# Graph attention layer on one core: GpSimd issues the adjacency's loads with a conversion to bf16, and DVE takes over the division and the residual add

**Trace summary.** One profiled execution on the slowest core, in us unless ns is written; L12 is line 12 of the kernel. 1 busy time (PEld: TensorE's weight loads), 2 busy tenths in 40 slices (PEclk: granted clock), 3 DMA queues, 4 the chain that ended last, 5 costly groups with the idle time before them and its releaser, 6 DMA issues.

```text
span 466.7 us, 9333 instructions
## 1 busy us (share of the span) xinstructions
PE 439.7 (94%) x3812; PEld 394.4 (85%) x3812; DVE 422.0 (90%) x480; ACT 392.2 (84%) x262; POOL 304.5 (65%) x173
## 2 busy tenths in 40 slices
PE   5987997999999999989999999999999999999994
PEld 5975876999999988878999998988999999889883
DVE  4966999999999999999999999999999999999601
ACT  2936878999999999999999999999999999999600
POOL 0000053347999999998889876777777776669825
PEclk9999899999999999999999999999999999999998
DMA  8991459999999999999999999999999999998971
GB/s 247 404 421 60 82 76 316 270 268 282 277 262 276 280 264 289 260 249 261 285 271 298 263 272 250 266 309 275 280 282 292 270 286 266 270 223 158 181 157 56
DMA packets 164650, 117.33 MB, mean 251 GB/s; under 512 B 147840, under 2 KB 160512, under 8 KB 160512
## 3 DMA queue, kind: packets, MB, share of 16 engines
q1 hardware_dynamic: 163920, 116.67, 97.7%
q10 hardware_dynamic: 688, 0.07, 0.1%
HBM read 75.83 MB, written 4.19 MB: 171 GB/s over the span
## 4 chain that ended last, share of the span: by engine, by line
SPq 47%; DVE 14%; issue 12%; PE 10%; DMA 9%; ACT 6%; POOL 2%; POOLq 0%; DVEq 0%; ACTq 0%
SPq L237 30%; SPq L245 10%; DMA out_dram<-o_sb 5%; DVE e L489 4%; DMA eT<-rows 4%; DVE mask L482 3%; SPq L222 3%; DVE eT L534 2%; SPq L227 2%; ACT e L385 2%; SPq L251 1%; ACT rows L398 1%; DVE h_lo L579 1%; PE ps L660 1%; PE ps L647 1%
## 5 line engine op out<-in xcount | busy, mean ns | idle before, releaser
L311 POOL TENSOR_SCALAR o_sb<-y,mv,rstd 128x256 f32<-128x256 f32 x32 | 117.8, 3681 | 49.7 <-DMA out_dram<-o_sb 45.5
L377 ACT ACTIVATE e<-e,s_col 128x4096 f32<-128x4096 f32 x32 | 118.8, 3714 | 22.8 <-DVE nmax L489 19.7
L306 POOL TENSOR_TENSOR rstd<-veps,powers 128x1 f32<-128x1 f32 x32 | 119.2, 3725 | 24.1 <-DVE veps L545 24.1
L489 DVE CUSTOM_DVE_ANT_0 e<-mask,nd_row 128x4096 f32<-128x4096 bf16 x30 | 133.6, 4453 | 1.0
L722 PE MATMUL ps<-h_hi,eT 128*128 128x256 f16 x560 | 124.0, 272 | 8.5 <-DMA eT<-rows 8.2
L734 PE MATMUL ps<-h_hi,eT 128*128 128x256 f16 x464 | 126.5, 273 | 0.0
L735 PE MATMUL ps<-h_lo,eT 128*128 128x256 f16 x464 | 126.5, 273 | 0.0
L736 PE MATMUL ps<-h_hi,eT 128*128 128x256 f16 x464 | 126.5, 273 | 0.0
L723 PE MATMUL ps<-h_lo,eT 128*128 128x256 f16 x560 | 124.0, 272 | 0.0
L385 ACT ACTIVATE e<-e,ebias 128x4096 f32<-128x4096 f32 x32 | 118.6, 3705 | 0.2 <-DVE ebias L513 0.2
L525 DVE TENSOR_TENSOR rows<-e,rows 128x2048 f16<-128x2048 f32 x33 | 75.6, 2291 | 3.8 <-ACT rows L398 3.8
(11 more groups left out here) (73 smaller groups left out, 406.9 us busy)
## 6 DMA issues: line engine op xcount, KB each, us to landing
e<-in_adj_dram SPq DMA_DIRECT2D x32, 2048.0 KB, 9.1
eT<-in_x_dram SPq DMA_DIRECT2D x8, 512.0 KB, 8.9
xr<-in_x_dram SPq DMA_DIRECT2D x32, 128.0 KB, 8.4
out_dram<-o_sb SPq DMA_DIRECT2D x32, 128.0 KB, 8.5
eT<-rows SPq DMA_TRANSPOSE x66, 5.3
w_sb<-in_L_gnn_W_dram SPq DMA_DIRECT2D x1, 256.0 KB, 3.6
ident<-in_identity_dram ACTq DMA_DIRECT2D x1, 64.0 KB, 6.2
eT<-nd_row SPq DMA_TRANSPOSE x4, 4.8
```

Source lines behind the costliest of these rows:

```text
L306: nc.gpsimd.tensor_tensor(rstd[:, r:r + 1], veps[:, r:r + 1], powers[:, 1:2], ALU.pow).then_inc(rstd_done, 1)
L311: nc.gpsimd.tensor_scalar(o_sb[:, t % 2, :], y[:, r, :], mv[:, r, 0:1], rstd[:, r:r + 1], ALU.subtract, ALU.mult).then_inc(norm_done, 1)
L377: nc.scalar.activation(w, w, ACT.Prelu, bias=s_col[:, t:t + 1], scale=-1.0, alpha=ALPHA).then_inc(prelu_done, 1)
L489: nc.vector.tensor_tensor_reduce(out=e32[:, t % NS, :], in0=mask[:], in1=nd_row[:], scale=1.0, scalar=3e38, op0=ALU.add, op1=ALU.min, accu ...
```

**Old kernel.**

| what | value |
|---|---|
| time, median of 3 runs | 468.86 us (467.22 to 469.13) |
| the profiled execution: its own time, its span | 468.51 us, 466.7 us |
| PE matmul, weight load busy | 439.7 us (94%), 394.4 us (85%) |
| DVE busy | 422.0 us (90%) |
| ACT busy | 392.2 us (84%) |
| GpSimd (POOL) busy | 304.5 us (65%) |
| packets of the one hardware queue that carries loads, stores and transposes, share of 16 engines' span | 97.7% |
| mean granted TensorE clock | 0.992 of full speed |

**Task.**

```python
# x 4096x256 fp32, adj 4096x4096 int32 of 0 and 1, W 256x256, a1 and a2 256
h = x @ W.T
src = h @ a1
dst = h @ a2
e = leaky_relu(src[:, None] + dst[None, :], negative_slope=0.2)
e = where(adj == 0, -9e15, e)
attention = softmax(e, axis=1)
y = x + attention @ h
out = (y - mean(y)) / sqrt(var(y) + 1e-5)      # over the 256 columns
```

**Modification.** Each adjacency load moves from SP's queue to GpSimd, which issues it as a converting DMA (int32 in HBM to bf16 in SBUF) into a new ring of three bf16 tiles, `edges`. The mask is computed in place there, from bf16 instead of int32, and masked_nd writes the fp32 tile, whose ring shrinks from four to three; the wait for its last readers moves from the load to masked_nd. Beside this, ACT's `scaled` and GpSimd's `add_x` are gone: DVE's `sum_x` computes accumulator x reciprocal + x in one operation, in the place between exp_bias and low_flipped, and `moments` follows one tile sooner. PE waits for sum_x where it waited for ACT. GpSimd normalises one tile sooner.

```diff
--- before.py
+++ after.py
@@ -30,7 +30,9 @@
     TP = 2
     NP = NT // TP
     RC = 3
-    NS = 4
+    NS = 3
+    NM = 4
+    NB = 3
     NA = 2
     NY = 4
     NE = 3
@@ -70,7 +72,7 @@
         e32 = sb("e32", [P, NS, N], fp32)
         rows = sb("rows", [P, 4, DC], fp16)
         eT = sb("eT", [P, 2 * NE, N], fp16)
-        mask = sb("mask", [P, N], bf16)
+        edges = sb("edges", [P, NB, N], bf16)
         h_hi = sb("h_hi", [P, NT, F], fp16)
         h_lo = sb("h_lo", [P, NT, F], fp16)
         nd_row = sb("nd_row", [P, N], fp32)
@@ -121,11 +123,11 @@
         sigma1 = sb("sigma1", [1, 1], fp32)
         ones = sb("ones", [1, P], fp32)
         sigma = sb("sigma", [P, 1], fp32)
-        d_terms = e32[:, 3, :].rearrange("p (t f) -> p t f", f=F)
+        d_terms = e32[:, 1, :].rearrange("p (t f) -> p t f", f=F)
         sq_dve = e32[:, 2, :].rearrange("p (g t f) -> p g t f", t=HG, f=F)
         sq_act = h_lo[:].rearrange("p t f -> p (t f)").bitcast(fp32).rearrange("p (g t f) -> p g t f", t=HG, f=F)
 
-        nmax = sb("nmax", [P, NS], fp32)
+        nmax = sb("nmax", [P, NM], fp32)
         nmax4 = sb("nmax4", [P, 2, 4], fp32)
         eb_neg = sb("eb_neg", [P, 2], fp32)
         ebias = sb("ebias", [P, 2], fp32)
@@ -177,7 +179,7 @@
         hhi_done = sem("hhi_done")
         hlo_done = sem("hlo_done")
 
-        adj_in = [sem(f"adj_in{r}") for r in range(NS)]
+        adj_in = [sem(f"adj_in{r}") for r in range(NB)]
         mask_done = sem("mask_done")
         piece_done = sem("piece_done")
         v_done = sem("v_done")
@@ -196,7 +198,6 @@
         dsum_done = sem("dsum_done")
         rden_done = sem("rden_done")
         xr_in = [sem(f"xr_in{r}") for r in range(2)]
-        scaled_done = sem("scaled_done")
         y_done = sem("y_done")
         stats_done = sem("stats_done")
         mv_done = sem("mv_done")
@@ -213,13 +214,6 @@
             for g in range(NG):
                 ts = slice(g * HG, (g + 1) * HG)
                 sp.dma_start(x_sb[:, ts, :], x_v[:, ts, :]).then_inc(x_in[g], 16)
-
-            def load(t):
-                r = t % NS
-                if t >= NS:
-                    sp.wait_ge(lo_done, turns_to(t - NS))
-                    sp.wait_ge(flip_done, flips_to(t - NS))
-                sp.dma_start(e32[:, r, :].bitcast(i32), adj_v[t]).then_inc(adj_in[r], 16)
 
             def load_x(t):
                 if t >= 2:
@@ -250,19 +244,11 @@
                 sp.wait_ge(norm_done, t + 1)
                 sp.dma_start(out_v[t], o_sb[:, t % 2, :]).then_inc(stored[t % 2], 16)
 
-            load(0)
-            load(1)
             load_x(0)
             load_x(1)
-            sp.wait_ge(xsq_dve_done, NG - SA)
-            load(2)
-            sp.wait_ge(dcol_done, NG)
-            load(3)
             for t in range(NT):
                 turn_hi(t)
                 turn_lo(t)
-                if t + NS < NT:
-                    load(t + NS)
                 if t >= 5:
                     store(t - 5)
                 if t >= 2 and t - 1 < NT:
@@ -281,24 +267,27 @@
             nc.gpsimd.memset(powers[:, 2:3], 0.5).then_inc(consts, 1)
             pool.wait_ge(consts, 4)
 
+            def load(t):
+                r = t % NB
+                if t >= NB:
+                    pool.wait_ge(v_done, t - NB + 1)
+                nc.gpsimd.dma_start(edges[:, r, :], adj_v[t]).then_inc(adj_in[r], 16)
+
+            pool.wait_ge(x_in[NG - 2], 16)
+            for t in range(NB):
+                load(t)
             pool.wait_ge(xsq_read, 1)
             nc.gpsimd.tensor_tensor(mag2[:, 0:1], xsq_max[:], powers[:, 2:3], ALU.pow).then_inc(xroot_ready, 1)
 
             def inv_sum(t):
                 pool.wait_ge(exp_done, t + 1)
                 if t >= 4:
-                    pool.wait_ge(scaled_done, t - 3)
+                    pool.wait_ge(y_done, t - 3)
                 nc.gpsimd.tensor_scalar(dsum[:, t % 2:t % 2 + 1], den[:, t % 4:t % 4 + 1], sigma[:, 0:1], None,
                                         ALU.mult).then_inc(dsum_done, 1)
                 pool.wait_ge(dsum_done, t + 1)
                 nc.gpsimd.tensor_tensor(rden[:, t % 4:t % 4 + 1], dsum[:, t % 2:t % 2 + 1], powers[:, 0:1],
                                         ALU.pow).then_inc(rden_done, 1)
-
-            def add_x(t):
-                r = t % NY
-                pool.wait_ge(scaled_done, t + 1)
-                pool.wait_ge(xr_in[t % 2], 16 * (t // 2 + 1))
-                nc.gpsimd.tensor_tensor(y[:, r, :], y[:, r, :], xr[:, t % 2, :], ALU.add).then_inc(y_done, 1)
 
             def normalise(t):
                 r = t % NY
@@ -322,19 +311,17 @@
             pool.wait_ge(s_copied, NP)
             shift(slice(TP, NT))
             pool.wait_ge(sigma_ready, 1)
+            load(NB)
             for t in range(NT):
                 if t >= 1:
                     inv_sum(t - 1)
-                if t >= 5:
-                    normalise(t - 5)
-                if t >= 3:
-                    add_x(t - 3)
+                if t + NB + 1 < NT:
+                    load(t + NB + 1)
+                if t >= 4:
+                    normalise(t - 4)
             inv_sum(NT - 1)
-            normalise(NT - 5)
-            for t in range(NT - 3, NT):
-                normalise(t - 1)
-                add_x(t)
-            normalise(NT - 1)
+            for t in range(NT - 4, NT):
+                normalise(t)
 
         @block.scalar
         def _(act):
@@ -406,14 +393,6 @@
                     at = DC + u * FC
                     act.wait_ge(flip_done, k + 1)
                     nc.scalar.copy(eT[:, 2 * r, at:at + FC], tp[k % RC]).then_inc(phi_done, 1)
-
-            def scaled(t):
-                act.wait_ge(prod_done, t + 1)
-                act.wait_ge(rden_done, t + 1)
-                if t >= NY:
-                    act.wait_ge(norm_done, t - NY + 1)
-                nc.scalar.activation(y[:, t % NY, :], acc[t % NA][:, 0:F], ACT.Copy, scale=rden[:, t % 4:t % 4 + 1]
-                                     ).then_inc(scaled_done, 1)
 
             act.wait_ge(sigma_ready, 1)
             for g in range(NP):
@@ -435,15 +414,11 @@
             high_flipped(1)
             for t in range(2, NT):
                 prelu(t)
-                if t >= 3:
-                    scaled(t - 3)
                 expo(t)
                 if t >= 3:
                     high_flipped(t - 1)
                 for k in range(TURNS[t]):
                     high(t, k)
-            for t in range(NT - 3, NT):
-                scaled(t)
 
         @block.vector
         def _(dve):
@@ -476,25 +451,27 @@
             nc.vector.tensor_reduce(xsq_max[:], xsq[:], AX.X, ALU.max).then_inc(xsq_read, 1)
 
             def penalty(t):
-                dve.wait_ge(adj_in[t % NS], 16 * (t // NS + 1))
-                if t >= 1:
-                    dve.wait_ge(v_done, t)
-                nc.vector.tensor_scalar(mask[:], e32[:, t % NS, :].bitcast(i32), 0.0, BIG, ALU.is_equal, ALU.mult
+                r = t % NB
+                dve.wait_ge(adj_in[r], 16 * (t // NB + 1))
+                nc.vector.tensor_scalar(edges[:, r, :], edges[:, r, :], 0.0, BIG, ALU.is_equal, ALU.mult
                                         ).then_inc(mask_done, 1)
 
             def masked_nd(t):
                 dve.wait_ge(mask_done, t + 1)
+                if t >= NM:
+                    dve.wait_ge(ebias_done, t - NM + 1)
                 if t >= NS:
-                    dve.wait_ge(ebias_done, t - NS + 1)
+                    dve.wait_ge(lo_done, turns_to(t - NS))
+                    dve.wait_ge(flip_done, flips_to(t - NS))
                 nc.vector.tensor_tensor_reduce(
-                    out=e32[:, t % NS, :], in0=mask[:], in1=nd_row[:], scale=1.0, scalar=3e38, op0=ALU.add,
-                    op1=ALU.min, accum_out=nmax[:, t % NS:t % NS + 1]).then_inc(v_done, 1)
+                    out=e32[:, t % NS, :], in0=edges[:, t % NB, :], in1=nd_row[:], scale=1.0, scalar=3e38, op0=ALU.add,
+                    op1=ALU.min, accum_out=nmax[:, t % NM:t % NM + 1]).then_inc(v_done, 1)
 
             def masked_nd_piece(t, k):
                 dve.wait_ge(mask_done, t + 1)
                 cols = slice(k * FC, (k + 1) * FC)
                 nc.vector.tensor_tensor_reduce(
-                    out=e32[:, t, cols], in0=mask[:, cols], in1=nd_row[:, cols], scale=1.0, scalar=3e38, op0=ALU.add,
+                    out=e32[:, t, cols], in0=edges[:, t, cols], in1=nd_row[:, cols], scale=1.0, scalar=3e38, op0=ALU.add,
                     op1=ALU.min, accum_out=nmax4[:, t, k:k + 1]).then_inc(piece_done, 1)
 
             def masked_nd_min(t):
@@ -505,13 +482,13 @@
                 r = t % 2
                 dve.wait_ge(v_done, t + 1)
                 dve.wait_ge(s_shifted, 2 if t < TP else 4)
-                nc.vector.tensor_scalar(eb_neg[:, r:r + 1], nmax[:, t % NS:t % NS + 1], ALPHA, as_shift[:, t:t + 1],
```

(25 more changed lines are left out.)

**Outcome.** The edit cost 2.9% of the run time.

The changed kernel took 486.2 us (median of 5 runs, 481.7 to 506.24) against 469.13 us (467.22 to 472.35) of the kernel before on the same chip. The ratio is 1.0288, with a 95% interval of 1.0242 to 1.0335: slower by 2.9%. Single runs of kernels with a second queue scatter much more than those of before; ratios compare the least disturbed runs, and where there is no ratio the best run is given.

The account below looks back on a forecast made before the run. The prediction took PE to bound the kernel from about 80 to 450 us, with DVE close behind. Its sum was 468.9 - 2.5 (tiles) - 1 (start-up) - 1.5 (end) = 463.9 us; it expected 464, range 457 to 477.

Parts of the forecast that it names:

- the strongest way to the other side: Load issue costs GpSimd several us a tile, or converting loads delay transposes; PE waits 0.5 us a tile: about 480 us; slower 0.26.
- GpSimd's issue under DVE's operations: Counter-argument: GpSimd's operations already wait under DVE's, so issuing the loads could cost it several us a tile.
- The 32 tiles: From about 80 to 450 us: DVE net -0.7 us a tile, PE lets 0.1 through, -2.5 us over 28 tiles.
- half of 4% of a 12.0 us tile: From 200 to 300 us PE issued at 96% of its 12.0 us-a-tile floor rate; half the missing 4% counted winnable.
- The end: After PE's last product: one DVE operation of about 0.45 us replaces 1.95 us of ACT and GpSimd, -1.5 us.
- The start-up: From 60 to 80 us, DVE 19.4 of 20 us busy: one or two cheaper masks give -1 us.

**Why the prediction was wrong.**

**The outcome's main cause is the second DMA queue.** In the changed kernel the adjacency's loads no longer stand behind the DMA transposes in one queue but run beside them on a queue of their own. In the start-up, before PE has transposed tiles in reserve, PE, ACT and DVE wait for a transpose that takes 19.1 us and not 5.65; PE's waits for transposes grow from 8.2 to 23.6 us, its granted clock drops to 0.76 from 80 to 100 us, and by 150 us the kernel is 22.8 us behind. Three comparisons show it. With everything else of the change in place and half-size unconverted loads (two kernels that leave out the real adjacency), SP's issue gave 463.8 us and GpSimd's 472.7. The kernel before with nothing moved but its loads from tile 4 on to GpSimd, unconverted, took 485.3 us at best against 468.4; with them moved to ACT it took 475.9 at best, 1.1% more than before.

**The failed step.** The prediction priced the loads' new queue at nothing in its sum and named late transposes only as the strongest way to the other side, "about 480 us", by GpSimd's time for issuing or by heavier converting loads. The outcome came by that way, but by neither of those two reasons. The issue took 0.62 us a load (747 ns at most), and the engines' time was 5.9 us a converting load and 5.8 an unconverted one. Nor did PE wait 0.5 us in each tile: the kernel was 23 us behind by 150 us, and from 150 to 430 us it won some 4.5 us back (2546 matmuls against 2505). That the 480 us of that passage lie near the measured 486.2 is luck.

**GpSimd's issue under DVE's operations: not the cause.** The Trainium skill, page "SBUF — State Buffer", section "SBUF: two separate sides", warns that DVE's two-port operations keep GpSimd from writing the descriptors of its DMAs. The 32 load issues took 542 to 747 ns each, so no such wait is seen at them. But most of them came while DVE worked out of PSUM or on a single column, so this kernel hardly puts the rule to the test. GpSimd's normalise did stretch, from 1.23 to 4.44 us. The ACT-issued loads, which GpSimd has no part in, held transposes up as well.

**The 32 tiles: right direction, mis-sized.** Forecast were 1.1 us less for the mask, 0.45 more for sum_x and 2.5 us won over 28 tiles. The mask went from 2285 to 1220 ns and sum_x took 0.48 us. The gain was larger than forecast: with the loads back on SP, PE was never idle from 150 to 430 us and issued 62 matmuls more than before, 6.7 us. The forecast's own sum does not follow from its reading either: it counted half of 4% of a 12.0 us tile as time to win, which is 0.24 us a tile and 6.7 in 28, but put in 0.1. The 12.0 us were a little low as well. They come from 186 matmuls in 20 us, a window so short that matmuls reaching in over its edges count; 918 in 100 us give 12.2 us for a tile's 112. And PE was not what bound these tiles alone: with the multiply-and-add added to DVE and the mask still from int32, the kernel took 485.1 us, with a period of 12.99 us a tile against 12.27. The multiply-and-add needs the cheaper mask.

**The end: right, but half of it did not arrive.** Forecast -1.5 us; from PE's last product to y the kernel took 0.5 us, before 1.95. From PE's last product to the end of the span it was 6.3 us against 7.0, as the last store ended 2.9 us after the normalise and not 2.2.

**The start-up: wrong sign, with either queue.** Forecast -1 from cheaper masks. DVE was busy 19.4 of 20 us there, but the transposes' landing stood right behind it: in the changed kernel DVE idled 7.4 us of the same 20. With the loads on SP too the start-up lost 2.7 us of matmuls by 150 us, where PE ran at a mean granted clock of 0.94 from 80 to 100 us. So the 463.8 us with the loads on SP lie close to the forecast 464 because two errors cancel: 2.7 lost and not 1 won, 6.7 won and not 2.5; besides, only half of the bytes were loaded.

**What stays open.** The 19.1 us of one transpose are accounted for: three loads were in flight beside it and took 16.1 us of the engines' time. But spreading these loads did not help: 488.5 us at best, and with every load held behind the last low transposes 484.9. In the first of these runs a transpose took 44.8 us while the queues together moved little, far more than the loads' 5.9 us each; this isn't explained. Nor do such stalls come in the start-up alone: in the kernel before with GpSimd's unconverted loads, one at 262.5 us held PE for 22.3 us in a run of 507.2. The full-size unconverted load on SP with the new ring was not run, so what the new ring and mask would give with all bytes loaded and one queue is not known; nor were the converting loads run without the multiply-and-add. The 13.5 us between GpSimd's half-size unconverted loads (472.7) and the changed kernel (486.2) mix bytes, packets and conversion.

**What to carry to other kernels.**

A load that stands behind a latency-critical transfer in one in-order queue is protected by that order; on another queue it becomes its rival, even where the bytes and the engines' time stay the same. Before moving a transfer to another issuer, list which transfers it will newly run beside, and look at the start-up first, where nothing is yet in reserve: 100 us in which PE is always busy say nothing of the 20 us that were lost before them. And where two halves of a change load and relieve the same engine, price each alone: here the half that loads it, without the other, cost 3.3%. Lastly, a total that meets the forecast is not yet a forecast that was right: compare it stage by stage.

**What the runs showed of the hardware that was not expected.**

- With two queues active, one of them transposing, the DMA engines at times moved far less than either kind alone: 0.30 MB in 6 us with two transposes and converting loads in flight (50 GB/s, the changed kernel with tile 3's load issued early). At the start of the kernel before, plain loads moved 404 to 421 GB/s in a slice of its page, and transposes alone, between 62 and 67 us, 185 to 238.
- A DMA that converts int32 to bf16 cost the engines as much as the unconverted one, 5.9 against 5.8 us for 2 MB read, though it writes half as much.
- The mask from bf16 in place took 1220 ns for 4096 columns, from int32 2285.
